# Two batches of an LSTM-like recurrence beside its two layers: four edits to the recurrent step

## The chip, the core and the metric

One core of a Trainium2 chip. TensorE multiplies matrices into PSUM, VectorE and ScalarE work element by element, GpSimd does a little of the set-up, and SyncE issues the transfers. Each engine runs its own list of instructions in order and waits on semaphores for the others.
## The reference

`x` has 2 sequences of 1024 rows of 256 numbers, `cond` one row of 256 for each sequence. Two layers, each with a conditioning part and a feed-forward part, and a residual sum after each:

```python
x = x + fp4_ffn(modulated(x, cond))          # layer one: blockwise fp4, silu(gate) * up, down
x_proj = x @ Wk                              # layer two, the recurrence
def step(carry, xp_t):
    c, h = carry
    f, o, g = split(xp_t + h @ Wr, 3)
    c_new = c * sigmoid(f) + (1 - sigmoid(f)) * tanh(g)
    h_new = sigmoid(o) * tanh(c_new)
    return (c_new, h_new), h_new
hs = scan(step, (cond, cond), x_proj)        # 1024 steps, each needs the h before it
x = x + experts(hs)                          # one of 32 experts for each row, by argmax of a router
```

The 1024 steps of the recurrence come one after the other; everything else can be done in blocks of rows.

## The kernel before

The rows are cut into 16 chunks (`CH`) of 64 steps of both sequences (128 rows). While chunk c runs its 64 recurrent steps, layer one of chunk c+1 and the router and experts of chunk c-1 run as background: after the recurrent products of step s, TensorE gets the background work that a table written out by hand gives to that s, and ScalarE and VectorE have such tables of their own. Chunk 0 has only layer one beside it, chunk 1 has layer one and part of the experts, chunk 15 only experts; the last chunk's own experts come after the recurrence.

In TensorE's table a step has mostly one of two things. Either one fp32 product of 256 columns: `modulated` (s 0 and 1), `second` (nine in s 2 to 10, and s 34 to 37, 50, 57, 58), `gate_up` (s 13 to 23), `out_bias` (33), `down` (42 to 47); `gate_up` of the third bank and `x_product` (51 to 56) have two products of 128 columns. Or a block of `first` (s 24 to 31, 38, 39, 41, 48, 59 to 62 in most chunks): two fp32 products of 128 columns against `w1_s`, which the trace shows as four records, and a bf16 product of 32 rows, `spread` times `oh_tb`, that makes all hidden values but the chosen expert's hugely negative before the relu. The steps 11, 12, 32, 40 and 49 have transposes or the router, 63 nothing. Chunk 15 has `first` in s 24 to 31 and 38 to 45.

A recurrent step (`recurrent`, L328) has 36 products, all of a 128x128 fp16 piece of the weights. The weights and h are split into a high and a low fp16 part; high by high, low by high and high by low are summed. The 24 products for f and g come first (two halves m of the output, two k of the input), then `lo_ready`, then `gf_done` is raised for m = 0 behind product 20 and for m = 1 behind product 24, then the 12 products for o and `o_done`. h has only two columns (two sequences), but each product reads it `REP` = 16 times, by a broadcast, so that 32 columns stream and the result stands 16 times in PSUM; of these copies the gates read the first one or two.

ScalarE (`gate_functions`, L603) then takes the sigmoids of f and g for each half (tanh is made from a sigmoid, so g stands twice), waits for `o_done`, takes o's sigmoid into `so`, and after that, for each half, waits for `c_ready` and takes the tanh of the new cell into `tc`. VectorE (`cell`, L816) makes the new cell of each half by a scan over five nodes, then the high part of h by half (L833, `hi_ready`, which releases the next step's products), the full h into `hist` (L835), a copy that keeps the cell (L837, `u_kept`), and the low part of both halves as h minus its high part (L840, `lo_ready`). VectorE's background comes after that.

The sums in PSUM start from `xp_gf` and `xp_o`, the projection of x, which VectorE writes ahead for four steps at a time (`seed_gf`, `seed_o`) into a ring of `RING` = 512 / (REP x 4) places.

Of the kernel before, what the change touches and what calls it, by code (L numbers as in the profile page):

```python
# [19 lines left out]
GATE_SCALE = W_SCALE * H_SCALE  # L20
FAR = 1e30
HIGH, LOW = 0, 1
PARTS = ((HIGH, HIGH), (HIGH, LOW), (LOW, HIGH))
NODE = 5

def build(nc, x, xt, condt, w_mod, w_gu, w_down, wk, wr, router, router_b, w1, b1, w2, b2, out):
# [13 lines left out]
    NQ = NB // GRP  # L41
    PIECE = 3 * D
    W = KD * B
    REP = 16
    LANE = 2 * B
    BLOCK = REP * LANE
    RING = 512 // BLOCK
# [2 lines left out]
    with ExitStack() as ctx:  # L50
        def sb(name, shape, dt=F32):
            return ctx.enter_context(nc.sbuf_tensor(name, shape, dt))
# [65 lines left out]
        xp_o = sb("xp_o", [P, STEPS, W])  # L118

        h16 = sb("h16", [P, 2, 2, KD, B], F16)
        fold = sb("fold", [P, W, NODE, 2])
        cells = sb("cells", [P, W, NODE])
        so = sb("so", [P, KD, B])
        tc = sb("tc", [P, KD, B])
        hist = sb("hist", [P, 2, KD, P])

# [125 lines left out]
        def _(pe):  # L254
# [73 lines left out]
            def recurrent(c, s):  # L328
                col = s % RING * BLOCK
                st = c * STEPS + s  # L330

                def pair(bk, lane, g, w, piece, m, k):
                    sums = gates[:, bk, col:col + BLOCK].rearrange("p (r q) -> p r q", q=LANE)
                    return pe.matmul(sums[:, :, lane * B:(lane + 1) * B],  # L334
                                     wr_h[:, w, k, g * D + m * P:g * D + (m + 1) * P],
                                     h16[:, s % 2, piece, k].unsqueeze(1).to_broadcast([P, REP, B]),
                                     start=False, stop=True, skip_group_check=True)

                for k in range(KD):
                    pe.wait_ge(hi_ready, KD * st + k + 1)  # L340
                    if k == 0 and s % SEED == 0:
                        pe.wait_ge(gf_seeded, c * (STEPS // SEED) + s // SEED + 1)
                    for m in range(KD):
                        for w in (HIGH, LOW):
                            pair(m, 0, 2, w, HIGH, m, k)
                            pair(m, 1, 0, w, HIGH, m, k)

                pe.wait_ge(lo_ready, st + 1)
                for m in range(KD):
                    for k in range(KD):  # L350
                        pair(m, 0, 2, HIGH, LOW, m, k)
                        mm = pair(m, 1, 0, HIGH, LOW, m, k)
                    mm.then_inc(gf_done, 1)
# [8 lines left out]
                for a, w in PARTS:  # L362
                    for m in range(KD):
                        for k in range(KD):
                            mm = pair(2, m, 1, w, a, m, k)
                mm.then_inc(o_done, 1)

            def route(m):
# [177 lines left out]
        def _(act):  # L546
# [56 lines left out]
            def gate_functions(c, s):  # L603
                col = s % RING * BLOCK
                st = c * STEPS + s
                for m in range(KD):
                    act.wait_ge(gf_done, KD * st + m + 1)
                    act.activation(fold[:, m * B:(m + 1) * B].rearrange("p b i q -> p b (i q)")[:, :, 4:7],  # L608
                                   gates[:, m, col:col + 3 * B].rearrange("p (q b) -> p b q", b=B), ACT.Sigmoid,
                                   scale=1.0 / GATE_SCALE).then_inc(gf_ready, 1)  # L610
                act.wait_ge(o_done, st + 1)
                act.activation(so[:].rearrange("p k b -> p (k b)"), gates[:, 2, col:col + W], ACT.Sigmoid,  # L612
                               scale=1.0 / GATE_SCALE).then_inc(o_ready, 1)
                for m in range(KD):
# [89 lines left out]
        def _(v):  # L704
# [106 lines left out]
            def seed_o(s):  # L811
                at = s % RING * BLOCK
                v.tensor_copy(gates[:, 2, at:at + SEED * BLOCK].rearrange("p (a r) -> p a r", r=BLOCK)[:, :, :W],  # L813
                              xp_o[:, s:s + SEED]).then_inc(o_seeded, 1)

            def cell(c, s):  # L816
                st = c * STEPS + s
                ahead = s + SEED if s % SEED == 0 and s + SEED < STEPS else 0 if s == STEPS - 2 and c + 1 < CH else None
# [11 lines left out]
                nxt = h16[:, (s + 1) % 2]  # L830
                for m in range(KD):
                    v.wait_ge(tc_ready, KD * st + m + 1)
                    v.scalar_tensor_tensor(nxt[:, HIGH, m], so[:, m], H_SCALE, tc[:, m], ALU.mult, ALU.mult).then_inc(hi_ready, 1)  # L833
                h = hist[:, c % 2, :, s::STEPS]
                v.scalar_tensor_tensor(h, so[:], H_SCALE, tc[:], ALU.mult, ALU.mult).then_inc(h_ready, 1)  # L835
# [37 lines left out]
            def background(c, s):  # L873
# [15 lines left out]
                if m >= 0:  # L889
# [4 lines left out]
                    elif s == 63 and m == CH - 2:  # L894
# [6 lines left out]
            at = linked(v.tensor_scalar(h16[:, 0, HIGH], cond_s[:], H_SCALE, None, ALU.mult))  # L901
# [8 lines left out]
            v.scalar_tensor_tensor(h16[:, 0, LOW], cond_s[:], H_SCALE, h16[:, 0, HIGH], ALU.mult,  # L910
                                   ALU.subtract).then_inc(lo_ready, 1)
# [91 lines left out]
```

## Time and profile before

| what | us |
|---|---|
| median of 3 runs | 1807.51 (1806.41 to 1809.02) |
| the profiled execution | 1812.43 |
| its span, first to last instruction | 1810.5 |
| TensorE busy, matmuls | 1678.8 (93%) |
| VectorE busy | 1128.8 (62%) |
| ScalarE busy | 807.6 (45%) |
| the 36864 recurrent products, busy | 1097.7 |
| mean granted clock | 0.957 |

Busy time is a mean over the whole span. The recurrence takes nearly all of it; before it lies the set-up with the weights' quantisation, behind it the last chunk's experts. Records of matmuls overlap, so their busy time and their mean length are longer than the distance from one to the next.

### The profile page before, as it was taken

What the parts mean: (1) busy time and instruction counts of PE and PEld (TensorE: products, weight loads), DVE (VectorE), ACT (ScalarE), POOL (GpSimd) and SP (SyncE); (2) the same over time, 40 slices, a digit from 0 to 9 for tenths busy, and PEclk for the clock granted to TensorE, in tenths of its full rate; (3) what the DMA queues carried; (4) which work ended last, traced back from release to release, by engine and by line L of the source; (5) the groups of instructions that cost most, each with busy time, mean ns of one, the idle gap of its engine ahead of it and who ended that gap; (6) DMA issues with size and microseconds to landing.
All of it is one profiled execution on the core that took longest, in us unless ns stands there. A gap on an engine that the chain in (4) does not pass through costs nothing.

```text
span 1810.5 us, 96765 instructions
## 1 busy us (share of the span) xinstructions
PE 1678.8 (93%) x40057; PEld 1371.3 (76%) x40057; DVE 1128.8 (62%) x8425; ACT 807.6 (45%) x5624; POOL 11.5 (1%) x12
## 2 busy tenths in 40 slices
PE   2588799999999999999999999999999999999898
PEld 1467687787778778787878778787887878787776
DVE  8566565756666565666756566665756666575541
ACT  1244444444444444444444444444444444444342
POOL 2000000000000000000000000000000000000000
PEclk9776699999999999999999999999999999999788
DMA  4000000000000000000000000000000000000000
GB/s 192 6 4 9 3 4 9 4 12 4 12 4 3 12 4 12 4 12 4 3 13 3 12 3 12 4 4 12 3 12 4 13 3 4 9 7 3 6 4 7
DMA packets 9560, 20.76 MB, mean 11 GB/s; under 512 B 1536, under 2 KB 7712, under 8 KB 8864
## 3 DMA queue, kind: packets, MB, share of 16 engines
q1 hardware_dynamic: 9120, 14.58, 2.3%
q8 instruction: 314, 5.14, 1.2%
q14 instruction: 126, 1.03, 0.2%
HBM read 12.48 MB, written 2.10 MB: 8 GB/s over the span
## 4 chain that ended last, share of the span: by engine, by line
PE 90%; DVE 5%; ACT 3%; issue 2%; DMA 0%; SPq 0%; DVEq 0%
PE gates L334 59%; PE turn_b L398 8%; PE mm_b L389 4%; PE mm_c L309 3%; PE mm_a L389 2%; PE mm_a L290 2%; PE turn_a L389 2%; PE mm_b L290 2%; DVE h L833 2%; ACT so L612 2%; PE mm_c L290 1%; PE mm_b L390 1%; PE mm_a L323 1%; PE mm_b L323 1%; PE mm_c L323 1%
## 5 line engine op out<-in xcount | busy, mean ns | idle before, releaser
L334 PEld LDWEIGHTS gates<-h,wr_h 128*128 128x128 f16 x36864 | 996.3, 96 | 335.7 <-DVE h L833 312.7
L334 PE MATMUL gates<-h,wr_h 128*128 128x32 f16 x36864 | 1097.7, 177 | 74.9 <-DVE h L833 55.5
L608 ACT ACTIVATE fold<-gates 128x6 f32<-128x6 f32 x2048 | 285.3, 178 | 774.2 <-PE gates L334 774.2
L824 DVE TENSOR_TENSOR_SCAN cells<-fold 128x10 f32<-128x10 f32 x2048 | 285.8, 179 | 432.2 <-ACT fold L608 425.6
L833 DVE SCALAR_TENSOR_TENSOR h<-so,tc 128x2 f16<-128x2 f32 x2048 | 259.9, 161 | 187.9 <-ACT tc L616 162.5
L616 ACT ACTIVATE tc<-cells 128x2 f32<-128x2 f32 x2048 | 297.0, 196 | 0.0
L612 ACT ACTIVATE so<-gates 128x4 f32<-128x4 f32 x1024 | 178.4, 174 | 126.0
L398 PE MATMUL turn_b<-w_s,hid 128*128 128x256 f32 x512 | 175.4, 429 | 0.0
L837 DVE COPY fold<-cells 128x4 f32<-128x4 f32 x1024 | 169.4, 165 | 0.0
L840 DVE TENSOR_TENSOR h<-hist,h 128x4 f16<-128x4 f32 x1024 | 166.3, 162 | 3.3 <-issue 3.3
L835 DVE SCALAR_TENSOR_TENSOR hist<-so,tc 128x4 f32<-128x4 f32 x1024 | 163.4, 160 | 0.0
L389 PE MATMUL mm_b<-hist,w_s 128*128 128x128 f32 x496 | 87.8, 301 | 0.0
L398 PEld LDWEIGHTS turn_b<-w_s,hid 128*128 128x128 f32 x512 | 79.7, 194 | 1.3
L309 PE MATMUL mm_c<-wdown_t,hq_t 128*128 128x256 f32 x192 | 67.1, 437 | 0.7 <-ACT hq_t L580 0.7
L389 PEld LDWEIGHTS mm_b<-hist,w_s 128*128 128x128 f32 x496 | 66.3, 194 | 0.5
L808 DVE COPY gates<-xp_gf 128x48 f32<-128x48 f32 x256 | 50.0, 195 | 7.9 <-ACT xp_gf L592 7.9
L290 PE MATMUL mm_a<-wgu_t,oq_t 128*128 128x256 f32 x128 | 46.4, 451 | 0.7 <-ACT wgu_t L554 0.7
L389 PE MATMUL mm_a<-hist,w_s 128*128 128x128 f32 x256 | 46.7, 308 | 0.0
L813 DVE COPY gates<-xp_o 128x16 f32<-128x16 f32 x256 | 43.5, 170 | 0.0
L290 PE MATMUL mm_b<-wgu_t,oq_t 128*128 128x256 f32 x128 | 43.4, 425 | 0.0
L389 PE MATMUL turn_a<-hist,w_s 128*128 128x128 f32 x240 | 41.4, 295 | 0.0
L628 ACT ACTIVATE hid<-mm_b,b_s 128x128 f32<-128x128 f32 x124 | 38.3, 364 | 4.3 <-PE mm_b L390 4.3
(144 smaller groups left out, 1012.6 us busy)
## 6 DMA issues: line engine op xcount, KB each, us to landing
w_s<-in_w SPq DMA_DIRECT2D x2, 2048.0 KB, 13.9
xt_s<-in_xt SPq DMA_DIRECT2D x16, 128.0 KB, 2.7
x_s<-in_x SPq DMA_DIRECT2D x16, 128.0 KB, 2.1
out<-y_s SPq DMA_DIRECT2D x16, 128.0 KB, 2.0
wq_s<-in_w_gu SPq DMA_DIRECT2D x3, 384.0 KB, 5.1
wr_s<-in_wr SPq DMA_DIRECT2D x1, 768.0 KB, 7.2
wk_s<-in_wk SPq DMA_DIRECT2D x1, 768.0 KB, 9.1
wq_s<-in_w_down SPq DMA_DIRECT2D x2, 352.0 KB, 7.6
```

Source lines behind the costliest of these rows:

```text
L290: mm = pe.matmul(bk[:, a0:a1], oq_t[:, k], wgu_t[:, k, n0 * P + a0:n0 * P + a1], start=(k == 0), stop=(k == KD - 1))
L334: return pe.matmul(sums[:, :, lane * B:(lane + 1) * B], wr_h[:, w, k, g * D + m * P:g * D + (m + 1) * P], h16[:, s % 2, piece, k].unsqueez ...
L389: pe.matmul(dst, w1_s[:, k, b0:b0 + P], hist[:, m % 2, k], start=(k == 0), stop=False)
L398: mm = pe.matmul(turn_b[:, :D], hid[:, q, j], w2_s[:, b0], start=False, stop=(b0 == NB - 1), skip_group_check=True)
L608: act.activation(fold[:, m * B:(m + 1) * B].rearrange("p b i q -> p b (i q)")[:, :, 4:7], gates[:, m, col:col + 3 * B].rearrange("p (q b) ...
L612: act.activation(so[:].rearrange("p k b -> p (k b)"), gates[:, 2, col:col + W], ACT.Sigmoid, scale=1.0 / GATE_SCALE).then_inc(o_ready, 1)
L616: act.activation(tc[:, m], cells[:, m * B:(m + 1) * B, NODE - 1], ACT.Tanh).then_inc(tc_ready, 1)
L824: v.tensor_tensor_scan(cells[:, m * B:(m + 1) * B].rearrange("p b i -> p (b i)"), half[:, :, 0], half[:, :, 1], 0.0, ALU.subtract, ALU.mul ...
L833: v.scalar_tensor_tensor(nxt[:, HIGH, m], so[:, m], H_SCALE, tc[:, m], ALU.mult, ALU.mult).then_inc(hi_ready, 1)
L835: v.scalar_tensor_tensor(h, so[:], H_SCALE, tc[:], ALU.mult, ALU.mult).then_inc(h_ready, 1)
L837: v.tensor_copy(fold[:, :, 1, 0], cells[:, :, NODE - 2]).then_inc(u_kept, 1)
L840: v.tensor_tensor(nxt[:, LOW], h, nxt[:, HIGH], ALU.subtract).then_inc(lo_ready, 1)
```

## The change

Four edits, all in the recurrent step or beside it.

- The low part: two `tensor_tensor_scan` operations, one for each half, take the place of one subtraction. `pace` holds tanh, o's sigmoid and a zero for each value of h, and `h_hi` a zero, the high part and minus 16; a scan over these runs gives o times tanh times 16 minus the high part. They stand ahead of `hist`, and `lo_ready` counts halves. TensorE waits for each half on its own, and its order is changed: all of m = 0 is complete behind product 16, m = 1 behind product 24.
- o's sigmoid stands between the two tanh, and `high_part(0)` waits for it.
- `REP` is 8: a recurrent product streams 16 columns. The ring has 16 places then.
- In `first` the product of `spread` and `oh_tb` comes before the two products with `w1_s`.

```diff
-    REP = 16
+    REP = 8
...
+        pace = sb("pace", [P, KD, B, TRIO])
+        h_hi = sb("h_hi", [P, 2, KD, B, TRIO], F16)
+        h_lo = sb("h_lo", [P, 2, KD, B, TRIO], F16)
...
+                def gf(w, part, m, k):
+                    product(m, 0, 2, w, part, m, k)
+                    return product(m, 1, 0, w, part, m, k)
+
+                pe.wait_ge(hi_ready, KD * st + 1)
...
+                for m in range(KD):
+                    gf(HIGH, h_hi, m, 0)
+                    gf(LOW, h_hi, m, 0)
+                pe.wait_ge(hi_ready, KD * st + 2)
+                gf(HIGH, h_hi, 0, 1)
+                gf(LOW, h_hi, 0, 1)
                 for k in range(KD):
...
+                    pe.wait_ge(lo_ready, KD * st + k + 1)
+                    mm = gf(HIGH, h_lo, 0, k)
+                mm.then_inc(gf_done, 1)
+                gf(HIGH, h_hi, 1, 1)
+                gf(LOW, h_hi, 1, 1)
+                for k in range(KD):
+                    mm = gf(HIGH, h_lo, 1, k)
+                mm.then_inc(gf_done, 1)
...
+                pe.matmul(dst, spread[:, b0:b0 + P], oh_tb[:], start=True, stop=False)
                 for k in range(KD):
-                    pe.matmul(dst, w1_s[:, k, b0:b0 + P], hist[:, m % 2, k], start=(k == 0), stop=False)
-                mm = pe.matmul(dst, spread[:, b0:b0 + P], oh_tb[:], start=False, stop=True)
+                    mm = pe.matmul(dst, w1_s[:, k, b0:b0 + P], hist[:, m % 2, k], start=False, stop=(k == KD - 1))
...
+                act.wait_ge(c_ready, KD * st + 1)
+                act.activation(pace[:, 0, :, 0], cells[:, :B, NODE - 1], ACT.Tanh)
                 act.wait_ge(o_done, st + 1)
-                act.activation(so[:].rearrange("p k b -> p (k b)"), gates[:, 2, col:col + W], ACT.Sigmoid,
+                act.activation(pace[:, :, :, 1], gates[:, 2, col:col + W].rearrange("p (k b) -> p k b", b=B), ACT.Sigmoid,
                                scale=1.0 / GATE_SCALE).then_inc(o_ready, 1)
-                for m in range(KD):
-                    act.wait_ge(c_ready, KD * st + m + 1)
-                    act.activation(tc[:, m], cells[:, m * B:(m + 1) * B, NODE - 1], ACT.Tanh).then_inc(tc_ready, 1)
+                act.wait_ge(c_ready, KD * st + 2)
+                act.activation(pace[:, 1, :, 0], cells[:, B:, NODE - 1], ACT.Tanh).then_inc(tc_ready, 1)
...
+                v.tensor_tensor_scan(run(h_lo[:, at, k]), run(pace[:, k]), run(h_hi[:, at, k]), H_SCALE, ALU.mult,
+                                     ALU.subtract).then_inc(lo_ready, 1)
...
+                v.wait_ge(o_ready, st + 1)
+                high_part(at, 0)
+                v.wait_ge(tc_ready, st + 1)
+                high_part(at, 1)
+                for k in range(KD):
+                    v.wait_ge(hi_ready, KD * (st + 1) + k + 1)
+                    low_part(at, k)
+                v.scalar_tensor_tensor(hist[:, c % 2, :, s::STEPS], pace[:, :, :, 1], H_SCALE, pace[:, :, :, 0], ALU.mult,
+                                       ALU.mult).then_inc(h_ready, 1)
                 v.wait_ge(c_ready, KD * (st + 1))
                 v.tensor_copy(fold[:, :, 1, 0], cells[:, :, NODE - 2]).then_inc(u_kept, 1)
-                v.wait_ge(h_ready, st + 1)
-                v.wait_ge(hi_ready, KD * (st + 2))
-                v.tensor_tensor(nxt[:, LOW], h, nxt[:, HIGH], ALU.subtract).then_inc(lo_ready, 1)
```

## Rows read from the trace of the kernel before

**Rows 1.** Page: busy time by engine, and the granted clock in 40 slices.
```profile
PE 1678.8 (93%) x40057; PEld 1371.3 (76%) x40057; DVE 1128.8 (62%) x8425; ACT 807.6 (45%) x5624; POOL 11.5 (1%) x12
...
PEclk9776699999999999999999999999999999999788
```

**Rows 2.** Waits: engine, line, releaser; total us, how often, longest.
```profile
PEld gates L334 <- DVE h L833: 312.7, 778, 0.7
```

**Rows 3.** Timeline of one step: start us, length us, engine, line, operation, how many.
```profile
934.08 1.06 PE L334 MATMUL gates<-h,wr_h 128*128 128x32 f16 x36 [0.56 <-DVE h L833]
...
934.78 0.28 ACT L608 ACTIVATE fold<-gates 128x6 f32<-128x6 f32 x2 [0.34 <-PE gates L334]
...
934.99 0.28 DVE L824 TENSOR_TENSOR_SCAN cells<-fold 128x10 f32<-128x10 f32 x2 [0.60 <-ACT fold L608]
...
935.18 0.17 ACT L612 ACTIVATE so<-gates 128x4 f32<-128x4 f32 x1
...
935.25 0.29 ACT L616 ACTIVATE tc<-cells 128x2 f32<-128x2 f32 x2
...
935.48 0.26 DVE L833 SCALAR_TENSOR_TENSOR h<-so,tc 128x2 f16<-128x2 f32 x2
...
935.70 1.06 PE L334 MATMUL gates<-h,wr_h 128*128 128x32 f16 x36
...
935.84 0.16 DVE L840 TENSOR_TENSOR h<-hist,h 128x4 f16<-128x4 f32 x1
```

**Rows 4.** Timeline of TensorE, a step with `first` at full clock.
```profile
929.07 1.06 PE L334 MATMUL gates<-h,wr_h 128*128 128x32 f16 x36
...
930.60 0.22 PE L390 MATMUL turn_a<-oh_tb,spread 32*128 32x128 bf16 x1
930.76 1.07 PE L334 MATMUL gates<-h,wr_h 128*128 128x32 f16 x36
```

**Rows 5.** Stretches: us, busy time (records) by engine, granted clock, DMA.
```profile
98.00:110.00 12.00, 8.50 (x254) 7.47 (x254) 7.88 (x60) 4.94 (x37) 0.00 (x0) 0.50 0.02 5
110.00:114.00 4.00, 3.92 (x80) 3.23 (x81) 2.02 (x20) 1.29 (x10) 0.00 (x0) 0.53 0.00 0
128.00:134.00 6.00, 4.32 (x138) 3.83 (x138) 4.39 (x33) 2.46 (x19) 0.00 (x0) 1.00 0.02 4
136.00:154.00 18.00, 12.41 (x380) 10.97 (x377) 13.32 (x95) 7.08 (x55) 0.00 (x0) 0.50 0.01 3
234.00:1668.00 1434.00, 1398.71 (x34156) 1141.38 (x34153) 917.23 (x7114) 678.36 (x4777) 0.00 (x0) 1.00 0.03 7
1797.00:1806.00 9.00, 9.00 (x52) 7.28 (x53) 0.00 (x0) 2.29 (x8) 0.00 (x0) 1.00 0.00 0
```

**Rows 6.** Timeline of TensorE at clock 0.50: alone, with 256 columns, with `first`.
```profile
99.91 1.14 PE L334 MATMUL gates<-h,wr_h 128*128 128x32 f16 x36 [0.55 <-DVE h L833]
101.60 1.14 PE L334 MATMUL gates<-h,wr_h 128*128 128x32 f16 x36 [0.55 <-DVE h L833]
...
1674.14 1.17 PE L334 MATMUL gates<-h,wr_h 128*128 128x32 f16 x36
...
1676.14 1.03 PE L334 MATMUL gates<-h,wr_h 128*128 128x32 f16 x31
...
1711.78 1.14 PE L334 MATMUL gates<-h,wr_h 128*128 128x32 f16 x36
1714.11 1.10 PE L334 MATMUL gates<-h,wr_h 128*128 128x32 f16 x36
```

**Rows 7.** Groups by line: busy us, mean ns of one, idle before.
```profile
L334 PE MATMUL gates<-h,wr_h 128*128 128x32 f16 x36864 | 1097.7, 177 | 74.9 <-DVE h L833 55.5 <-DVE gates L808 1.5 <-DVE h L840 0.2
...
L824 DVE TENSOR_TENSOR_SCAN cells<-fold 128x10 f32<-128x10 f32 x2048 | 285.8, 179 | 432.2 <-ACT fold L608 425.6
...
L833 DVE SCALAR_TENSOR_TENSOR h<-so,tc 128x2 f16<-128x2 f32 x2048 | 259.9, 161 | 187.9 <-ACT tc L616 162.5
...
L742 DVE TENSOR_TENSOR q_near<-q_near,q_unit 128x256 f32<-128x256 f32 (+4 forms) x54 | 28.6, 531 | 0.3
```

More of the change, by code:

```diff
@@ L22 @@
 HIGH, LOW = 0, 1
-PARTS = ((HIGH, HIGH), (HIGH, LOW), (LOW, HIGH))
 NODE = 5
+TRIO = 3
 def build(nc, x, xt, condt, w_mod, w_gu, w_down, wk, wr, router, router_b, w1, b1, w2, b2, out):
@@ L330, in recurrent, with product @@
                 st = c * STEPS + s
-                def pair(bk, lane, g, w, piece, m, k):
+                def product(bk, lane, g, w, part, m, k):
                     sums = gates[:, bk, col:col + BLOCK].rearrange("p (r q) -> p r q", q=LANE)
@@ L335, in pair @@
                                      wr_h[:, w, k, g * D + m * P:g * D + (m + 1) * P],
-                                     h16[:, s % 2, piece, k].unsqueeze(1).to_broadcast([P, REP, B]),
+                                     part[:, s % 2, k, :, 1].unsqueeze(1).to_broadcast([P, REP, B]),
                                      start=False, stop=True, skip_group_check=True)
-                for k in range(KD):
-                    pe.wait_ge(hi_ready, KD * st + k + 1)
-                    if k == 0 and s % SEED == 0:
-                        pe.wait_ge(gf_seeded, c * (STEPS // SEED) + s // SEED + 1)
-                    for m in range(KD):
[L344 to L353, printed above, removed]
+                def gf(w, part, m, k):
+                    product(m, 0, 2, w, part, m, k)
+                    return product(m, 1, 0, w, part, m, k)
+                pe.wait_ge(hi_ready, KD * st + 1)
+                if s % SEED == 0:
+                    pe.wait_ge(gf_seeded, c * (STEPS // SEED) + s // SEED + 1)
+                for m in range(KD):
[4 more added lines that the diff above has]
+                gf(LOW, h_hi, 0, 1)
+                for k in range(KD):
+                    pe.wait_ge(lo_ready, KD * st + k + 1)
[6 more added lines that the diff above has]
+                mm.then_inc(gf_done, 1)
                 if st == 0:
@@ L361, in recurrent @@
                     pe.wait_ge(o_seeded, (c + 1) * (STEPS // SEED) + 1)
-                for a, w in PARTS:
+                for w, part in ((HIGH, h_hi), (LOW, h_hi), (HIGH, h_lo)):
                     for m in range(KD):
                         for k in range(KD):
-                            mm = pair(2, m, 1, w, a, m, k)
+                            mm = product(2, m, 1, w, part, m, k)
                 mm.then_inc(o_done, 1)
@@ L610, in gate_functions @@
                                    scale=1.0 / GATE_SCALE).then_inc(gf_ready, 1)
+                act.wait_ge(c_ready, KD * st + 1)
+                act.activation(pace[:, 0, :, 0], cells[:, :B, NODE - 1], ACT.Tanh)
                 act.wait_ge(o_done, st + 1)
-                act.activation(so[:].rearrange("p k b -> p (k b)"), gates[:, 2, col:col + W], ACT.Sigmoid,
+                act.activation(pace[:, :, :, 1], gates[:, 2, col:col + W].rearrange("p (k b) -> p k b", b=B), ACT.Sigmoid,
                                scale=1.0 / GATE_SCALE).then_inc(o_ready, 1)
-                for m in range(KD):
-                    act.wait_ge(c_ready, KD * st + m + 1)
-                    act.activation(tc[:, m], cells[:, m * B:(m + 1) * B, NODE - 1], ACT.Tanh).then_inc(tc_ready, 1)
+                act.wait_ge(c_ready, KD * st + 2)
+                act.activation(pace[:, 1, :, 0], cells[:, B:, NODE - 1], ACT.Tanh).then_inc(tc_ready, 1)
             def keep_onehot(m):
@@ L814, in seed_o, with high_part, low_part, run @@
                               xp_o[:, s:s + SEED]).then_inc(o_seeded, 1)
+            def high_part(at, k):
+                v.scalar_tensor_tensor(h_hi[:, at, k, :, 1], pace[:, k, :, 1], H_SCALE, pace[:, k, :, 0], ALU.mult,
+                                       ALU.mult).then_inc(hi_ready, 1)
+            def low_part(at, k):
+                def run(t):
+                    return t.rearrange("p b i -> p (b i)")[:, :W + 1]
+                v.tensor_tensor_scan(run(h_lo[:, at, k]), run(pace[:, k]), run(h_hi[:, at, k]), H_SCALE, ALU.mult,
+                                     ALU.subtract).then_inc(lo_ready, 1)
             def cell(c, s):
@@ L829, in cell @@
                     seed_gf(ahead)
[L830 to L835, printed above, removed]
+                at = (s + 1) % 2
+                v.wait_ge(o_ready, st + 1)
[7 more added lines that the diff above has]
+                                       ALU.mult).then_inc(h_ready, 1)
                 v.wait_ge(c_ready, KD * (st + 1))
                 v.tensor_copy(fold[:, :, 1, 0], cells[:, :, NODE - 2]).then_inc(u_kept, 1)
-                v.wait_ge(h_ready, st + 1)
-                v.wait_ge(hi_ready, KD * (st + 2))
-                v.tensor_tensor(nxt[:, LOW], h, nxt[:, HIGH], ALU.subtract).then_inc(lo_ready, 1)
                 if ahead is not None:
@@ L900, in _ @@
             v.tensor_scalar(ys[:], cond_s[:], D ** -0.5, None, ALU.mult)
-            at = linked(v.tensor_scalar(h16[:, 0, HIGH], cond_s[:], H_SCALE, None, ALU.mult))
+            v.memset(pace[:, :, :, 2], 0.0)
+            v.memset(h_hi[:, :, :, :, 0], 0.0)
+            at = linked(v.memset(h_hi[:, :, :, :, 2], -H_SCALE))
+            v.wait_ge(chain, at)
+            at = linked(v.tensor_scalar(h_hi[:, 0, :, :, 1], cond_s[:], H_SCALE, None, ALU.mult))
             v.wait_ge(chain, at)
@@ L909, in _ @@
             v.tensor_tensor(wmod2[:], wmod_s[:], wmod_s[:], ALU.mult).then_inc(squared, 1)
-            v.scalar_tensor_tensor(h16[:, 0, LOW], cond_s[:], H_SCALE, h16[:, 0, HIGH], ALU.mult,
-                                   ALU.subtract).then_inc(lo_ready, 1)
+            at = linked(v.scalar_tensor_tensor(h_lo[:, 0, :, :, 1], cond_s[:], H_SCALE, h_hi[:, 0, :, :, 1], ALU.mult,
+                                               ALU.subtract))
+            v.wait_ge(chain, at)
+            v.engine_nop().then_inc(lo_ready, KD)
             v.engine_nop().then_inc(hi_ready, KD)
```

3 lines of the change are left out of this document (removed).

## The prediction

> **What bounds the kernel now.** I read the page first [rows 1]: TensorE is busy for 93% of the span, and its granted clock is 1.0 almost throughout, with two dips, just after the recurrence starts and before the end. Busy TensorE is not yet the bound, so I read the waits next [rows 2]: 778 of the 1024 recurrent steps begin with TensorE waiting for the state `h` of VectorE (L833), in total 312.7 us. Then one whole step in order of time [rows 3]. The reader is to see a ring: 36 recurrent products, ScalarE's two gate sigmoids (L608), VectorE's two scans (L824), ScalarE's sigmoid of o (L612) and two tanh (L616), the two products o times tanh (L833), and the next step's first product, 1.62 us after the first (934.08 to 935.70). Background matmuls fill TensorE's gap. Where the background is `first` (four fp32 products of 128 columns and one bf16 mask product) TensorE has no gap, and the step takes 1.69 us [rows 4]: there the bound is TensorE itself. Last I read the clock stretch by stretch [rows 5], and the steps at the lower clock [rows 6], because the change halves what a recurrent product streams.
>
> **The chain, at full clock.** A product's mean is 0.177 us [rows 7], and 36 of them take 1.06 us [rows 3], so they start (1.06 - 0.177) / 35 = 0.025 us apart. Counted from a step's first product, today: the gates of half m=0 are complete with product 20 (19 x 0.025 + 0.177 = 0.65), L608 starts at 0.70, L824 at 0.91, o's sigmoid at 1.10 (product 36 ends at 1.06), the tanh behind it at 1.17, L833 at 1.40, and the next product at 1.62 [rows 3]. So a handover between engines costs 0.03 to 0.05, and 0.06 from the end of L833 (1.40 + 0.16) to TensorE.
>
> With the new order half m=0 is complete with product 16, four products or 0.10 earlier: L608 at 0.60, the scan 0.21 behind it as today (934.78 to 934.99) at 0.81, the first tanh at 0.81 + 0.179 + 0.03 = 1.02, done at 1.22 (two tanh take 0.29 and the second starts 0.09 after the first, so one takes 0.20). Today that tanh stands behind o's sigmoid in ScalarE's queue; now it is ahead, and o's sigmoid, at 1.10 as before, ends at 1.10 + 0.17 = 1.27. `high_part(0)` waits for it: 1.31 + 0.161 + 0.06 = 1.53 for the next step's first product instead of 1.62. The gain is **0.09 us a step** where the chain is the bound, and what is late next is o's sigmoid, behind all 36 products. The second half: tanh at 1.22, done at 1.42, `high_part(1)` at 1.45, landed at 1.67; it is wanted by product 9 of the next step, 1.53 + 0.20 = 1.73. Covered, by 0.06.
>
> **The low parts.** One subtraction of 0.16 us (L840, at 1.76 in the step [rows 3]) becomes two scans of 5 elements, ahead of `hist` and of the copy that keeps u. No row shows a 5-element scan; between a 2-element operation (0.161, L833) and the 10-element scan (0.179, L824) [rows 7] I take 0.17. The first can start behind `high_part(1)` at 1.52, landed by 1.75, wanted by product 13 at 1.83; the second waits for `high_part(1)`'s result, 1.45 + 0.16 + 0.03 = 1.64, landed by 1.87, wanted by product 15 at 1.88. So at nothing, with only 0.01 of cover; if the second is late, TensorE's queue stops there with o's products and the background behind it. Behind these waits on VectorE stand `hist` (read at a chunk's end) and the u copy, which now starts near 1.80, 0.27 into the next step, for a scan at 0.81: covered. A background operation of VectorE then starts near 0.35 instead of 0.22; with the 0.531 us of L742 [rows 7] it would end at 0.88 and push the scan by 0.07 in such steps, at full clock only.
>
> **The mask product first.** Today the 32-row bf16 product stands between 128-row ones; first in its group it still does, with two switches of row count a block, not one less. I cost it at nothing in 240 steps. From its start to the next step's first product there are 0.16 us (930.60 to 930.76 [rows 4]), of which its 128 columns are 0.05 at 2.4 GHz; the other 0.11 is what one such switch could give or cost: bounds of -0.11 and +0.11 us. The memsets and the wait in the set-up run once: under 1 us.
>
> **Eight reads instead of sixteen.** A product streams 16 columns instead of 32. At full clock this gives nothing: products start 0.025 us apart, while 32 columns at 2.4 GHz are 0.013, so columns don't set the interval. At the lower clock the 36 products take 1.14 instead of 1.06 us [rows 6, 3]; half the columns give back between none and all of that 0.08. No row has a 16-column product; I take 0.03, the middle. By the Trainium skill (TensorE: Matmul & The Clock Gate, "Wait — 56ns, not 53.3ns?") starts never come closer than about 25 ns however few the columns; an estimate by that page, against 26.7 ns for 32 columns at 1.2 GHz, gives 36 x 1.7 ns = 0.06, and a sum 0.03 x 870 = 26 us lower.
>
> The other side of this edit decides. At 98 to 110 us the recurrence runs nearly without background: 254 products in 12 us, clock 0.50, that is 1.2 GHz, and it stays there; at 110 to 114 the background fp32 products come in, 80 products in 4 us, and the clock rises to 1.00 (128 to 134 still has it, without background); then it falls and stays at 0.50 from 136 to 154. The tail holds 1.00 with 52 products in 9 us [rows 5]. So it isn't the number of products that raises it: 21 short ones a us don't, 20 a us with longer ones among them do, and 6 long ones a us keep it. What differs is how much each streams. The recurrence's 36 x 32 = 1152 columns a step now become 576, with the same background. In a step at 1.2 GHz with a 256-column background product that step period is still near 2.00 us (1674.14 to 1676.14 [rows 6]), so TensorE gets half of the recurrent columns in the same time, and I expect the clock, which falls soon after the recurrence begins, not to rise again before the tail. No row shows this mix; it lies between the stretch without background and the one with, and for each recurrent product it is below both. In the long middle (234 to 1668, clock 1.00) it would then be 0.50.
>
> The price comes from rows at either level. A step with a 256-column background product: 2.00 at 0.50, less 0.03, 1.97 instead of 1.62: +0.35. A step with `first`: 1711.78 to 1714.11 is 2.33, less 0.03, instead of 1.69: +0.61. There the state is ready long before TensorE is, so the shorter chain gives nothing. A step with little or no background: the chain again, with 36 products in 1.11: 1.11 + 0.04 + 0.17 + 0.04 + 0.16 + 0.06 = 1.58 instead of 1.62 at full or 1.69 at the low clock (99.91 to 101.60).
>
> How many of each: chunks 2 to 14 have 42 steps with one 256-column product (or two of 128), 16 with `first`, 6 with transposes, the router or nothing; chunk 0 has 25, 0 and 39, chunk 1 33, 16 and 15, chunk 15 26, 16 and 22. That makes 630, 240 and 154.
>
> **The sum.** 630 x 0.35 = 220; 240 x 0.61 = 146; 154 x -0.06 = -9; some steps at the start and end have the low clock today, -4: +353 us. The profiled execution spans 1810.5 us and took 1812.4, 4.9 above the median 1807.5; on it 2165, and against the median **2160 us**. Bounds: products' interval +-0.03 x 870 = 26, mask +-0.11 x 240 = 26, the rest +-0.05 x 154 = 8: 2100 to 2220.
>
> **Rivals.** *The clock holds (not slower).* Fewer columns don't matter as long as products keep coming: then 784 steps gain 0.09 = 71 us, and the 240 with `first` nothing; with some pushed scans 1740 us (1700 to 1775). It decides if the middle's clock stays at 1.00 with 16-column products. For it: TensorE never waits long there. Against: at 128 to 134 its waits were about half a us a step (0.55 at 99.91 [rows 6]) and the clock still fell behind that stretch. The Trainium skill (same page, "HAM oscillation — how this bites in real kernels") puts the loss of clock down to long idle gaps between bursts; by it the clock would hold here and the time be this rival's. The trace, where it fell with gaps of 0.55 us, speaks against that.
>
> *The clock comes and goes.* Dense blocks hold or regain 1.00, sparse steps lose it, as in the dips of today. With half of the steps at each level (1740 + 2160) / 2 = 1950 us. For it: the 256-column background is unchanged. Against: once low, nothing in the step is denser than in what failed to raise it, per recurrent product.
>
> *The change does not shorten the chain, and the clock holds.* The second low scan lands late by 0.09 and TensorE waits at product 15 in each step: 1.62 again, 1807 us, no change. For it: only 0.01 of cover. Against: a wait inside the 36 products must exceed that cover by 0.09, more than half a VectorE operation.
>
> **How the numbers follow.** Forecast 0.79; clock holds 0.13; comes and goes 0.06; no change 0.02. The forecast's own range is 2100 to 2220; to leave no more than 2 in 10 out, the range reaches down through the third case: 1900 to 2220. Within 0.2% (3.6 us, about what a measurement here tells from no change): 0.02. Faster: 0.13. Slower: 0.85.
>
> **What would show it.** The granted clock of the middle: 0.50 makes the forecast right, 1.00 wrong. Step periods of 1.97 and 2.30 there, TensorE without waits for `h`. L616's first tanh ahead of L612, some 0.1 after the scan's start plus its length; in any step at 1.00 with little background, 1.53. Products' interval at 0.50: 25 or 26.7 ns. If TensorE waits for the low scans, the cover was misjudged.

## The result: slower by a fifth, with TensorE's clock at 0.50

| what | before | after |
|---|---|---|
| median, us | 1807.69 | 2200.04 |
| lowest and highest of 4 runs, us | 1806.41, 1809.02 | 2196.81, 2203.62 |
| ratio, 95% interval | | 1.2174 (1.2159 to 1.2188) |
| span of the profiled execution, us | 1810.5 | 2201.9 |
| mean granted clock | 0.957 | 0.52 |
| from the first recurrent step's start to the last one's, us | 1688.7 | 2083.6 |

The prediction was 2160 us, range 1900 to 2220. The profile after, first the lines of the page that answer to [rows 1]: busy time by engine, and the granted clock in 40 slices.

```profile
PE 2106.7 (96%) x40057; PEld 1798.2 (82%) x40057; DVE 1327.2 (60%) x9452; ACT 948.1 (43%) x5624; POOL 11.5 (1%) x12
...
PEclk9655555555555555555555555555555555555556
```

The row of nines in [rows 1] has become a row of fives. Stretch by stretch, as in [rows 5] (us, busy time and records of PE, PEld, DVE, ACT, POOL, granted clock, DMA):

```profile
84.00:87.50 3.50, 3.38 (x86) 2.73 (x87) 2.12 (x19) 1.53 (x10) 0.00 (x0) 0.94 0.02 5
87.50:98.00 10.50, 7.50 (x247) 6.95 (x245) 8.08 (x61) 4.89 (x32) 0.00 (x0) 0.50 0.02 5
110.00:114.00 4.00, 4.00 (x82) 3.18 (x80) 2.20 (x19) 1.54 (x11) 0.00 (x0) 0.50 0.01 4
...
234.00:2000.00 1766.00, 1759.95 (x33380) 1505.46 (x33377) 1066.39 (x7828) 780.44 (x4672) 0.00 (x0) 0.50 0.02 6
2185.00:2201.00 16.00, 14.03 (x73) 10.84 (x72) 0.42 (x1) 3.42 (x12) 0.00 (x0) 0.96 0.03 9
```

The recurrence starts at 84 us. The clock falls some 3 us later and comes back only in the tail, where the last chunk's experts run without recurrent products. The telling row is 110 to 114: the same background, `gate_up`, comes in beside which the clock rose to 1.00 in the kernel before [rows 5], and now it stays at 0.50, with TensorE busy all the time.

Of the waits, the one that led in [rows 2] (312.7 us, 778 times; columns: total us, times, longest) is left in 170 steps:

```profile
PEld gates L335 <- DVE h_hi L826: 83.7, 170, 0.7
```

So the state is early in most steps, and TensorE sets the pace. Its timeline, two steps with a 256-column product and two with `first` (start us, length us, line, operation, how many; a step begins with its row of 12 products):

```profile
1030.50 0.52 PE L335 MATMUL gates<-h_hi,wr_h 128*128 128x16 f16 x12
...
1031.41 0.26 PE L335 MATMUL gates<-h_lo,wr_h 128*128 128x16 f16 x4
1031.52 1.20 PE L291 MATMUL mm_c<-wgu_t,oq_t 128*128 128x128 f32 x4
1032.51 0.51 PE L335 MATMUL gates<-h_hi,wr_h 128*128 128x16 f16 x12
...
1034.51 0.52 PE L335 MATMUL gates<-h_hi,wr_h 128*128 128x16 f16 x12
...
1036.85 0.51 PE L335 MATMUL gates<-h_hi,wr_h 128*128 128x16 f16 x12
...
1039.16 0.52 PE L335 MATMUL gates<-h_hi,wr_h 128*128 128x16 f16 x12
```

1030.50 to 1032.51 and to 1034.51 are steps of 2.01 and 2.00 us; 1034.51 to 1036.85 and to 1039.16 are steps of 2.34 and 2.31. The recurrent part, 36 products of 16 columns, is the first 1.02 us of the first of them (1030.50 to 1031.52). Sorted by what stands in TensorE's table, means in us from the starts of all steps in the two traces (the last step has no next start); the last column is the growth of the whole row:

| steps | count | before | forecast | after | growth of all, us |
|---|---|---|---|---|---|
| one 256-column product or two of 128 | 629 | 1.63 | 1.97 | 2.018 | +243 |
| `first` | 240 | 1.70 | 2.30 | 2.322 | +149 |
| little or no background | 154 | 1.65 | 1.58 | 1.67 | +3 |

The sum is 395 us, all of the difference between the two recurrences (2083.6 - 1688.7).

### The profile page after: what moved, and what is told of

Its sections match the earlier page's. It is cut to its first block, busy times and chain, and to the rows that moved or that the text cites. A ratio compares the mean times of both kernels' runs of the same rounds, so it can differ in the third digit from the quotient of the medians.

```text
span 2201.9 us, 96770 instructions
## 1 busy us (share of the span) xinstructions
PE 2106.7 (96%) x40057; PEld 1798.2 (82%) x40057; DVE 1327.2 (60%) x9452; ACT 948.1 (43%) x5624; POOL 11.5 (1%) x12
## 4 chain that ended last, share of the span: by engine, by line
PE 93%; DVE 4%; ACT 2%; issue 1%; DMA 0%; SPq 0%; DVEq 0%
PE gates L335 44%; PE turn_b L406 12%; PE mm_b L398 6%; PE mm_c L310 5%; PE mm_a L398 3%; PE turn_a L398 3%; PE mm_b L291 3%; PE mm_a L291 3%; PE mm_c L291 2%; PE mm_a L324 1%; PE mm_c L324 1%; PE mm_b L324 1%; PE mm_a L259 1%; PE mm_b L396 1%; PE turn_a L303 1%
## 5 line engine op out<-in xcount | busy, mean ns | idle before, releaser
L335 PEld LDWEIGHTS gates<-h_hi,wr_h 128*128 128x128 f16 x24576 | 1021.5, 106 | 295.4 <-issue 125.8
L335 PE MATMUL gates<-h_hi,wr_h 128*128 128x16 f16 x24576 | 1076.6, 177 | 38.6 <-DVE h_hi L826 37.1
L335 PE MATMUL gates<-h_lo,wr_h 128*128 128x16 f16 x12288 | 747.5, 176 | 0.0
L335 PEld LDWEIGHTS gates<-h_lo,wr_h 128*128 128x128 f16 x12288 | 569.8, 105 | 0.0
L826 DVE SCALAR_TENSOR_TENSOR h_hi<-pace 128x2 f16<-128x2 f32 x2048 | 306.6, 166 | 115.5 <-ACT pace L622 3.4
L834 DVE TENSOR_TENSOR_SCAN h_lo<-pace,h_hi 128x5 f16<-128x5 f32 x2048 | 300.5, 168 | 0.0
L406 PE MATMUL turn_b<-w_s,hid 128*128 128x256 f32 x512 | 296.1, 685 | 0.0
L620 ACT ACTIVATE pace<-cells 128x2 f32<-128x2 f32 x1024 | 209.1, 204 | 30.6 <-DVE cells L845 0.2
L625 ACT ACTIVATE pace<-cells 128x2 f32<-128x2 f32 x1024 | 211.5, 207 | 0.0
L622 ACT ACTIVATE pace<-gates 128x4 f32<-128x4 f32 x1024 | 178.6, 174 | 0.0
L860 DVE SCALAR_TENSOR_TENSOR hist<-pace 128x4 f32<-128x4 f32 x1024 | 159.3, 156 | 0.0
```

The lines of the kernel that those rows point to most:

```text
L335: return pe.matmul(sums[:, :, lane * B:(lane + 1) * B], wr_h[:, w, k, g * D + m * P:g * D + (m + 1) * P], part[:, s % 2, k, :, 1].unsqueez ...
L406: mm = pe.matmul(turn_b[:, :D], hid[:, q, j], w2_s[:, b0], start=False, stop=(b0 == NB - 1), skip_group_check=True)
L620: act.activation(pace[:, 0, :, 0], cells[:, :B, NODE - 1], ACT.Tanh)
L622: act.activation(pace[:, :, :, 1], gates[:, 2, col:col + W].rearrange("p (k b) -> p k b", b=B), ACT.Sigmoid, scale=1.0 / GATE_SCALE).then_ ...
L625: act.activation(pace[:, 1, :, 0], cells[:, B:, NODE - 1], ACT.Tanh).then_inc(tc_ready, 1)
L826: v.scalar_tensor_tensor(h_hi[:, at, k, :, 1], pace[:, k, :, 1], H_SCALE, pace[:, k, :, 0], ALU.mult, ALU.mult).then_inc(hi_ready, 1)
```

## Experiments: which part costs, and what the others are worth

All are compared with runs of the kernel before on the same chip (1806 to 1809 us). Where an interval is given it is from four runs; a time without one is from a single run.

### The reads alone, in the kernel before (b8)

```diff
-    REP = 16
+    REP = 8
```

> The kernel before with 8 reads in a product, nothing else. Theory: the clock is 0.50 from chunk 0 to the end, steps of 2.00 and 2.33, time 2190 to 2210 us, as the changed kernel's. Rival (waits and strides): the clock stays at 1.00 and the time at 1800 to 1810 us.

Measured: 2203.03 us, ratio 1.2182 (1.2126 to 1.2237). The granted clock in 40 slices, on the page:

```profile
PEclk6655555555555555555555555555555555555556
```

And TensorE's timeline, two steps with a 256-column product:

```profile
1000.46 1.15 PE L334 MATMUL gates<-h,wr_h 128*128 128x16 f16 x36
...
1002.46 1.15 PE L334 MATMUL gates<-h,wr_h 128*128 128x16 f16 x36
```

One number, with none of the other edits, gives the time of the whole change to within its interval (2200.04). Where the clock rose in the kernel before [rows 5], it stays at 0.50 here too:

```profile
110.00:114.00 4.00, 4.00 (x82) 3.17 (x79) 1.62 (x14) 1.29 (x10) 0.00 (x0) 0.50 0.00 0
```

`REP` also sets the size of the ring, 16 places instead of 8; the runs with 12 and 10 reads further down keep 8. The 2.00 us step [rows 6] is there with half the columns, and 36 products still take 1.15 us, so they start (1.15 - 0.175) / 35 = 0.028 apart in the mean.

### The change with sixteen reads (a16)

```diff
-    REP = 8
+    REP = 16
```

> The changed kernel with 16 reads in a product again. Theory (the 16 columns alone cost the clock, the other edits shorten the chain): clock 1.00 in the middle, steps with a 256-column background 1.53, steps with first about 1.69, time 1725 to 1745 us. Rival (the clock is lost because of the new waits inside the 36 products or the strided reads of h): the middle stays at 0.50 and the time at 2190 to 2210 us.

Measured: 1865.58 us, ratio 1.0325 (1.0308 to 1.0342), granted clock 0.957. The clock is back, and the kernel is still 59 us slower than before (1806.26 on this chip): a miss by more than 120 us, and the other three edits seemed to cost time where I had them gain 0.09 a step. Its TensorE, one step:

```profile
931.40 0.51 PE L335 MATMUL gates<-h_hi,wr_h 128*128 128x32 f16 x12
931.76 0.27 PE L335 MATMUL gates<-h_lo,wr_h 128*128 128x32 f16 x4
931.87 0.25 PE L335 MATMUL gates<-h_hi,wr_h 128*128 128x32 f16 x4
931.97 0.26 PE L335 MATMUL gates<-h_lo,wr_h 128*128 128x32 f16 x4
932.08 0.38 PE L335 MATMUL gates<-h_hi,wr_h 128*128 128x32 f16 x8
932.31 0.26 PE L335 MATMUL gates<-h_lo,wr_h 128*128 128x32 f16 x4
932.42 0.41 PE L317 MATMUL turn_a<-ident,x 128*128 128x128 f32 x2
933.04 0.50 PE L335 MATMUL gates<-h_hi,wr_h 128*128 128x32 f16 x12 [0.20 <-DVE h_hi L826]
```

From the first product to the background there are 1.02 us (931.40 to 932.42), where 36 products 0.025 apart take 0.90. Nothing in these rows is a wait: the products themselves stand further apart. Taken one by one they are 25 ns apart with one half of h and 32 ns with the other, and which half has the 32 changes from step to step. What differs from the kernel before is where the two values of h lie: next to each other there, three fp16 places (6 bytes) apart here.

### The mask product last, with sixteen reads (a16_masklast)

```diff
-                pe.matmul(dst, spread[:, b0:b0 + P], oh_tb[:], start=True, stop=False)
                 for k in range(KD):
-                    mm = pe.matmul(dst, w1_s[:, k, b0:b0 + P], hist[:, m % 2, k], start=False, stop=(k == KD - 1))
+                    pe.matmul(dst, w1_s[:, k, b0:b0 + P], hist[:, m % 2, k], start=(k == 0), stop=False)
+                mm = pe.matmul(dst, spread[:, b0:b0 + P], oh_tb[:], start=False, stop=True)
```

> The changed kernel with 16 reads and the mask product last in its group, as before. Theory (two switches of row count in either order): within 5 us of a16. Rival (the order matters, since steps with first are bound by TensorE): up to 26 us from a16, 0.11 us in each of 240 steps.

Measured: 1866.4 us, ratio 1.0328 (1.0313 to 1.0343), beside 1865.58 for a16; the 240 steps with `first` take 1.816 us in the mean beside 1.822. The order in the group is worth nothing that these runs can tell.

### Places of three in the kernel before (b16_stride)

The tile `h16` gets three places for each value, as `h_hi` has, and the middle one is used; nothing else changes.

```diff
-        h16 = sb("h16", [P, 2, 2, KD, B], F16)
+        h16 = sb("h16", [P, 2, 2, KD, B, 3], F16)
...
-                                     h16[:, s % 2, piece, k].unsqueeze(1).to_broadcast([P, REP, B]),
+                                     h16[:, s % 2, piece, k, :, 1].unsqueeze(1).to_broadcast([P, REP, B]),
```

> The kernel before with its fp16 state spread to every third element, nothing else: the same 16 reads, waits and order. Theory (place of the two elements): the 18 products of a step whose elements lie in two 16-byte pieces are 32 ns apart, the other 18 25 ns; steps 0.11 to 0.12 longer, time 1900 to 1935 us. Rival (waits and order of the changed kernel made a16 slow): 1805 to 1812 us.

Measured: 1944.02 us, 9 above the range, clock 0.948. TensorE:

```profile
931.00 1.19 PE L334 MATMUL gates<-h,wr_h 128*128 128x32 f16 x36
932.04 0.69 PE L389 MATMUL mm_a<-hist,w_s 128*128 128x128 f32 x4
```

The 36 products take 1.19 us instead of 1.06 [rows 3]. Product by product they are 25 ns apart for two of the four pieces (high part of k = 0, low part of k = 1) and 32 ns for the other two. With the tile's layout worked out in bytes from its start, the two values lie at 2 and 8, 14 and 20, 26 and 32, 38 and 44: those 32 ns apart are the ones of which the two values fall on either side of a multiple of 16 bytes. The layout alone costs 137 us in the kernel before (1806.77 on this chip).

### Places of four (a16_quad)

The change with 16 reads, and four places for each value, so that both values of a half lie within one 16 bytes. The scan runs one element further; the fourth place holds one and zero.

```diff
-TRIO = 3
+TRIO = 4
...
-    REP = 8
+    REP = 16
...
-                    return t.rearrange("p b i -> p (b i)")[:, :W + 1]
+                    return t.rearrange("p b i -> p (b i)")[:, :W + 2]
...
+            v.memset(pace[:, :, :, 3], 1.0)
+            v.memset(h_hi[:, :, :, :, 3], 0.0)
```

> The changed kernel with 16 reads and four places for each value of h instead of three (a fourth place carries the scan's 16 on), so that the two fp16 elements that a product reads over and over lie 8 bytes apart within one 16-byte piece for every half and step. Theory (a product is slower where its two elements lie in two such pieces, which half of them do with three places: 32 ns against 25 in the a16 run): all products 25 to 26 ns apart, steps of 1.53 to 1.56, time 1725 to 1750 us. Rival (any stride slows the reads, or the waits inside the 36 products do): intervals as in a16, 1860 to 1870 us.

Measured: **1753.16 us** (1751.97 to 1757.31), ratio **0.9706** (0.9689 to 0.9722), clock 0.951. This beats both kernels and is 3 us above the range, with steps inside theirs. One step in order of time:

```profile
930.62 0.47 PE L335 MATMUL gates<-h_hi,wr_h 128*128 128x32 f16 x12
...
930.94 0.25 PE L335 MATMUL gates<-h_lo,wr_h 128*128 128x32 f16 x4
...
931.04 0.25 PE L335 MATMUL gates<-h_hi,wr_h 128*128 128x32 f16 x4
...
931.23 0.38 ACT L616 ACTIVATE fold<-gates 128x6 f32<-128x6 f32 x2 [0.72 <-PE gates L335]
...
931.44 0.38 DVE L845 TENSOR_TENSOR_SCAN cells<-fold 128x10 f32<-128x10 f32 x2
...
931.65 0.21 ACT L620 ACTIVATE pace<-cells 128x2 f32<-128x2 f32 x1
931.76 0.16 ACT L622 ACTIVATE pace<-gates 128x4 f32<-128x4 f32 x1
931.85 0.21 ACT L625 ACTIVATE pace<-cells 128x2 f32<-128x2 f32 x1
931.95 0.30 DVE L826 SCALAR_TENSOR_TENSOR h_hi<-pace 128x2 f16<-128x2 f32 x2
932.17 0.29 DVE L834 TENSOR_TENSOR_SCAN h_lo<-pace,h_hi 128x6 f16<-128x6 f32 x2
...
932.17 0.47 PE L335 MATMUL gates<-h_hi,wr_h 128*128 128x32 f16 x12
```

The products are 25 ns apart again, so it is not the stride as such that costs: the two values are further apart here, 8 bytes, than in a16. The chain is the predicted one: from 930.62 the gates at +0.61, the scan at +0.82, the first tanh at +1.03, the high part at +1.33, the next step at +1.55. The 12 products with the high part are followed by `h_lo` after 0.32 us (930.62 to 930.94), which is 12 x 0.026: the low scans are in time.

### The same, with o's sigmoid ahead of both tanh (a16_quad_oldact, a16_quad_oldact2)

```diff
-                act.wait_ge(c_ready, KD * st + 1)
-                act.activation(pace[:, 0, :, 0], cells[:, :B, NODE - 1], ACT.Tanh)
+                if st:
+                    act.wait_ge(h_ready, st)
                 act.wait_ge(o_done, st + 1)
                 act.activation(pace[:, :, :, 1], ...
+                act.wait_ge(c_ready, KD * st + 1)
+                act.activation(pace[:, 0, :, 0], cells[:, :B, NODE - 1], ACT.Tanh).then_inc(tc_ready, 1)
...
```

VectorE's `high_part` of each half then waits for that half's tanh.

> a16_quad with ScalarE's order of before: o's sigmoid ahead of both tanh, and the state's first half waiting for its tanh. Theory (the gain of a step comes from the first tanh standing ahead of o's sigmoid): the first tanh starts near 1.17 behind o's sigmoid again, steps of 1.60 to 1.63 instead of 1.55, time 1795 to 1815 us. Rival (the gain comes from the low parts and TensorE's order alone): 1750 to 1760 us.

Measured: 1858.86 us, steps of 1.68: more than the theory or its rival had. The sigmoid needs a wait for `hist` there, since it now writes `pace` ahead of everything that implies that `hist` is done. So a second kernel has no such wait, but `pace` twice, by turns:

```diff
-        pace = sb("pace", [P, KD, B, TRIO])
+        pace = sb("pace", [P, 2, KD, B, TRIO])
...
-                if st:
-                    act.wait_ge(h_ready, st)
...
```

> The version with 16 reads in places of four, with o's sigmoid ahead of both tanh as in the kernel before, and pace in two buffers used by turns, so that the wait of ScalarE for hist, which the first run of this order needed ahead of the sigmoid, is not there. Theory A (the position of the sigmoid alone is worth what the chain says): the sigmoid starts 1.10 behind the step's first product, the high part at 1.40, the next product at 1.62 instead of 1.55, so 0.07 in some 784 steps: 1753 + 55 = 1808 us (1795 to 1820). Theory B (ScalarE takes up the sigmoid late whatever wait stands ahead of it, since it is then the engine's only work in hand): the sigmoid at 1.16 again, steps of 1.68, 1850 to 1865 us.

Measured: 1805.79 us, as theory A had it (1808). The timeline of the first kernel (a16_quad_oldact), from a step's first product to o's sigmoid:

```profile
1000.40 0.46 PE L335 MATMUL gates<-h_hi,wr_h 128*128 128x32 f16 x12
...
1001.56 0.18 ACT L622 ACTIVATE pace<-gates 128x4 f32<-128x4 f32 x1 [0.18 <-PE gates L335]
```

And of the second (a16_quad_oldact2), one whole step; L620 is the sigmoid here, L623 the first tanh:

```profile
930.13 0.47 PE L335 MATMUL gates<-h_hi,wr_h 128*128 128x32 f16 x12
...
931.24 0.18 ACT L620 ACTIVATE pace<-gates 128x4 f32<-128x4 f32 x1
931.30 0.20 ACT L623 ACTIVATE pace<-cells 128x2 f32<-128x2 f32 x1
...
931.53 0.26 DVE L826 SCALAR_TENSOR_TENSOR h_hi<-pace 128x2 f16<-128x2 f32 x2 [0.21 <-ACT pace L623]
...
931.75 0.47 PE L335 MATMUL gates<-h_hi,wr_h 128*128 128x32 f16 x12
```

Without the extra wait the sigmoid starts 1.11 us into the step and the step takes 1.62, the length of the kernel before [rows 3], though its gates come 0.10 earlier. The position of the sigmoid is worth 0.07 a step, 1805.79 - 1753.16 = 53 us, and with it undone nothing of the gain is left. No run moves the sigmoid with TensorE's old order, so what that order contributes stays open. With the extra wait the sigmoid starts at 1.16, although what it waits for had ended 0.8 us before, and the kernel takes another 53 us. The two kernels differ in that wait and in the second `pace`; I put the 53 us down to the wait, which no run shows by itself.

### The same, with the low part by subtraction behind `hist` (a16_quad_sub)

The two scans are taken out, and behind `hist`:

```diff
+                v.wait_ge(h_ready, st + 1)
+                for k in range(KD):
+                    v.wait_ge(hi_ready, KD * (st + 1) + k + 1)
+                    v.tensor_tensor(h_lo[:, at, k, :, 1], hist[:, c % 2, k, s::STEPS], h_hi[:, at, k, :, 1],
+                                    ALU.subtract).then_inc(lo_ready, 1)
```

> a16_quad with the low part by two subtractions of the high part from hist, behind hist, instead of two scans ahead of it. Theory (the early order of TensorE needs the low parts by products 13 and 15): the low parts land some 0.1 to 0.2 later than with the scans, TensorE waits for them inside the 36 products, steps of 1.62 to 1.72, time 1810 to 1880 us. Rival (the low parts have cover to spare): 1750 to 1765 us.

Measured: 1849.33 us, steps of 1.67. VectorE and TensorE in one step:

```profile
1012.14 0.16 DVE L857 SCALAR_TENSOR_TENSOR hist<-pace 128x4 f32<-128x4 f32 x1
1012.15 0.47 PE L335 MATMUL gates<-h_hi,wr_h 128*128 128x32 f16 x12
1012.34 0.23 DVE L862 TENSOR_TENSOR h_lo<-hist,h_hi 128x2 f16<-128x2 f32 x2
...
1012.56 0.28 PE L335 MATMUL gates<-h_lo,wr_h 128*128 128x32 f16 x4
1012.69 0.25 PE L335 MATMUL gates<-h_hi,wr_h 128*128 128x32 f16 x4
...
1013.82 0.47 PE L335 MATMUL gates<-h_hi,wr_h 128*128 128x32 f16 x12
```

`h_lo` starts 0.19 later behind the high part's operations, and the first product that reads it stands 0.41 behind the step's first, not 0.32; four such products then take 0.13 instead of 0.10. That is the 0.12 by which the step is longer. In TensorE's new order m = 0 needs the low part at product 13 and not at 17, so a late low part stops the chain itself.

### Twelve and ten reads (a12, b12, a10_quad)

The reads alone are cut, and the places in PSUM stay those of 16:

```diff
-    REP = 16
+    REP = 12
...
-    BLOCK = REP * LANE
+    BLOCK = 16 * LANE
```

a12 is the change with 12 reads:

> The changed kernel with 12 reads, 24 columns a product, in places of 16 (864 columns a step between 576 and 1152). Theory: the clock lies at or between the two: either 1.00 in the dense stretches of the middle and 0.50 in the sparse ones, 1740 to 1950 us, or 0.50 throughout, 2190 to 2210. Rival (waits and strides): 0.50 throughout, 2190 to 2210 us.

b12 is the kernel before with 12:

> The kernel before with 12 reads in places of 16. Theory (the clock goes by what streams): as in a12 the clock holds in most of the middle and is lost in more sparse stretches than before, products at 25 ns, time 1810 to 1850 us; a12 is then 2 to 4% below it by its shorter chain alone. Rival (12 reads are enough in any kernel): 1805 to 1808 us, clock as before.

a10_quad is the version in places of four, with 10:

> a16_quad with 10 reads in places of 16: 720 columns a step, between 576 (clock lost for good) and 864 (held in most of the middle). Theory (the clock goes by what streams, whatever the layout): the granted clock over the span lies between 0.52 and 0.93, more of the sparse stretches at 0.50, time 1780 to 2150 us. Rival (the layout with three places lost the clock): clock 0.95, time 1745 to 1760 us.

Measured: a12 1778.27 us (mean granted clock 0.933), b12 1834.5 (0.916), a10_quad 1889.14 (0.785). The clock of a10_quad:

```profile
PEclk6765698888976797897678988776978777978676
```

At ten reads the clock goes and comes within each chunk, with steps of 1.54 at 1.00 and 2.00 at 0.50, both with a 256-column product. With 16 columns fewer than the kernel before (8 reads) it is lost, with 8 fewer (12 reads) nearly held. The product's layout weighs less too with 24 columns: a12, in places of three, has products 25 to 27 ns apart, and is 3.1% below b12.

## Why the prediction was right, and where it was off

**The clock: right.** The prediction had half the columns lose 1.00 for good, from the rows of before alone [rows 5]; b8 does just that with no other edit, and at 110 to 114 us the clock fails to rise on background that raised it before. With 8, 10, 12 and 16 reads the mean clock of the changed kernel's forms is 0.52, 0.785, 0.93 and 0.95. The rule of the Trainium skill (TensorE: Matmul & The Clock Gate, "HAM oscillation — how this bites in real kernels"), by which long idle gaps lose the clock, would have kept it here; b8's and the change's middle, with TensorE busy in 99.5% and 99.7% of it (1757.37 and 1759.95 of 1766 us), more than in the kernel before at 1.00 (1398.71 of 1434 us [rows 5]), speaks against it as a full account. What the chip measures is not settled by these runs; they show that, at the same number of products in a step, fewer columns in each went with a lower clock in every form that was run.

**The price of a 256-column step: the mechanism right, the size short.** The term was 2.00 less 0.03 for 16 columns, called the middle between nothing and 0.08, which would be 0.04. They gave back nothing: products of 16 columns at 0.50 stand 26.7 to 28 ns apart, like those of 32, and the steps are 2.00 (585 of the 629), not 1.97. The other 44 take 2.21 to 2.24 and the count had put them among the 2.00: 15 with `out_bias`, a product of 32 rows, 15 with a `down` product of 64 rows, and 14 with the transposition of the one-hot rows beside `gate_up`; in the kernel before all three kinds took 1.62. Together that is the mis-sized term: 0.048 x 629 + 0.022 x 240 = 35 us of the 42 by which the recurrence's growth (395) exceeded the sum (353). The Trainium skill (same page, "Wait — 56ns, not 53.3ns?") has starts no closer than about 25 ns; by it 0.06 would have come back, and the trace at 0.50 disagrees, while at 1.00 its 25 ns is what [rows 3] show.

**Steps with little background: short by 0.09.** Forecast 1.58, measured 1.67. The 78 steps with only the chain take 1.62, and 30 with the router or with four transposes of `hq` 1.85 and 1.91, bound by TensorE, which has no gap in them at 0.50. 0.09 x 154 = 14 us. The rest, some 7 us the other way, lies in the kernel before, whose mean steps are about 0.01 longer than the rows I took.

**The chain at full clock: right, and nearly hidden.** Forecast 1.53, measured 1.55 in a16_quad. The 0.02 is o's sigmoid: I had it start at 1.10, when its products end, but ScalarE starts it 0.11 behind the first tanh, at 1.14 (931.65 to 931.76). The gain of 0.07 needs the sigmoid's move: with ScalarE's old order, the new products and scans give 1.62. At 0.50 TensorE is the bound in most steps; the gain shows only where the chain still is, as in the 78 steps without background: 1.62 beside 1.69 in b8, 5 us in all.

**The low parts at nothing: right.** A scan of five elements takes 0.168 us in the mean where I took 0.17, and the cover of 0.01 held. a16_quad_sub prices what it avoids: 0.12 a step, more than the gain. So, in TensorE's new order, the sigmoid's move pays only with a low part that is early.

**The mask at nothing: right** (1865.58 and 1866.4 with 16 reads; at 0.50, `first` steps of 2.322 in the change beside 2.334 in b8).

**The rival "the clock holds", 1740 us: its condition didn't come, its price fits what there is.** The change itself had the clock at 1.00 for nearly all of its first two steps (0.94 over 84 to 87.5 us):

```profile
84.12 0.46 PE L335 MATMUL gates<-h_hi,wr_h 128*128 128x16 f16 x12 [1.49 <-DVE gates L817]
...
85.05 0.68 PE L259 MATMUL mm_a<-wmod_s,xm 128*128 128x256 f32 x2
85.67 0.47 PE L335 MATMUL gates<-h_hi,wr_h 128*128 128x16 f16 x12
...
87.22 0.49 PE L335 MATMUL gates<-h_hi,wr_h 128*128 128x16 f16 x12
```

Both take 1.55 us (84.12 to 85.67 to 87.22), with a 256-column product beside them, and 0.93 from the first product to the background. And a16_quad, with the clock kept, comes with 1753.16 to within 1% of 1740. What the prediction didn't see is that keeping the clock by 16 reads has a price of its own: with 32 columns, `h_hi` in places of three makes half of the products 32 ns apart, 36 products take 1.02 instead of 0.90, which eats the chain's gain and lengthens `first` steps from 1.70 to 1.82, and a16 takes 1865.58. The prediction read "products start 0.025 us apart, columns don't set the interval" from a layout with neighbouring values and didn't ask whether it would hold for the new one. With its own 16 columns it does hold nearly, as the two steps show, so the forecast was untouched. **"The clock comes and goes"**, 1950 us, is what ten reads do (1889.14).

## What to carry to other kernels

Columns that seem wasted can be what keeps TensorE's clock up: before narrowing a stream of short products, find in the trace a stretch in which the clock failed to rise, and ask whether the change makes the rest look like it; then price every step from rows at 0.50. When a tile gets new places between its values, look at the interval of the products that read it, not only at the operations that write it. And price an edit of a chain by undoing it alone in the best version: here undoing the sigmoid's move took the whole gain, undoing the early low part took more than the gain, and undoing the mask's move nothing.

## What the runs showed of the hardware

- A moving operand of 32 columns that repeats two fp16 values takes 25 ns from one product to the next at full clock where both lie within one aligned 16 bytes, and 32 ns where they don't (b16_stride, 1944.02 us beside 1807; a16 1865.58 beside a16_quad 1753.16). At 0.50 the latter are 32 ns apart too (a16, 32.2 at both clocks). With 24 columns the two kinds are 25.1 and 26.3 ns apart at full clock (a12), so the cost is nearly hidden. That the border is at 16 bytes fits the pattern of the pieces in two layouts and its absence in a third, if the tiles start at such a border; no run shifted it by itself. The Trainium skill (Advanced Engine Details and Errata, "SBUF Cachelines") states lines of 16 bytes and a penalty where each access goes to another one; b16_stride agrees, with 7 ns for 32 columns.
- With the same number of products in a step, the mean granted clock was 0.52, 0.785, 0.93 and 0.95 with 16, 20, 24 and 32 columns each in the forms of the changed kernel; the kernel before gave 0.51, 0.916 and 0.957 with 16, 24 and 32.
- At 0.50, products of 16 columns start as far apart (26.7 to 28 ns) as products of 32 [rows 6].
- With a wait of ScalarE for something that ended 0.8 us earlier, put ahead of a wait for the last product, the sigmoid started 0.05 us later and the kernel took 53 us longer than one with a second buffer in its place (1858.86 and 1805.79). That the wait is the cause is not shown by itself.
